# Selective scan: decays in PSUM, one scan per channel block, rows of B repeated by DMA

## Time and profile before

| | us |
|---|---|
| median of 3 runs (2569.35 to 2579.36) | 2578.05 |
| span of the profiled execution | 2572.3 |
| busy in the span: PE / DVE / ACT / POOL | 2086.2 / 1681.1 / 1183.6 / 616.8 |
| first scan starts / last scan starts | 1400.8 / 1833.4 |
| window 1400.8 to 1700 (299.2 long): PE / DVE / ACT / POOL busy | 257.8 / 293.2 / 286.0 / 184.8 |
| 1500 to 1700: granted TensorE clock | 1.00 |
| window 1300 to 1390 (90 long): DVE / ACT busy | 64.4 / 59.3 |
| transposes of the turn (L3669), mean of one | 0.279 |
| GpSimd's product dt*u, 512 columns (L3843), mean of one | 3.7 |
| the split of the rows on VectorE (L3349 to L3354), mean of one | 0.41 to 0.68 |

### The profile page before, as it was taken

The page is one execution under the profiler, slowest core; times in us unless marked ns, Lnnn a source line. Parts: engine busy times, 40 slices in busy tenths (PEclk is TensorE's granted clock), DMA queues, the critical chain, the costliest instruction groups (busy, mean ns, idle before and its releaser), DMA issues. The chain is left out here.

```text
span 2572.3 us, 29406 instructions
## 1 busy us (share of the span) xinstructions
PE 2086.2 (81%) x10565; PEld 1317.0 (51%) x10565; DVE 1681.1 (65%) x2882; ACT 1183.6 (46%) x1873; POOL 616.8 (24%) x578
## 2 busy tenths in 40 slices
PE   6997898792799979879694888888798989283885
PEld 4665567681233336767531444444475654261574
DVE  5553454426767845622387999999875767858775
ACT  3443322001456653311156999999932236312340
POOL 2554121211322103012002556575201200000100
PEclk9998998796899998979896999999899989696896
DMA  1002202234953100124310000000031000000001
GB/s 50 2 2 73 99 1 99 89 128 117 125 76 59 16 22 1 59 94 161 101 49 17 1 1 1 1 1 1 34 103 38 1 0 1 0 8 22 1 1 39
DMA packets 88804, 108.68 MB, mean 42 GB/s; under 512 B 14367, under 2 KB 79788, under 8 KB 87629
## 3 DMA queue, kind: packets, MB, share of 16 engines
q1 hardware_dynamic: 80366, 94.18, 14.2%
q0 software_dynamic: 2880, 7.48, 0.8%
q10 hardware_dynamic: 5408, 5.07, 0.7%
HBM read 79.70 MB, written 27.00 MB: 41 GB/s over the span
## 5 line engine op out<-in xcount | busy, mean ns | idle before, releaser
L3749 DVE TENSOR_TENSOR_SCAN l2s_h<-l2w_aw 128x2048 f32<-128x2048 f32 x64 | 290.1, 4533 | 5.3 <-ACT l2s_rs L3872 5.2
L3677 PE MATMUL l2s_big<-g_xn,g_ident 128*128 128x512 f32 x512 | 259.6, 609 | 5.3 <-ACT l2s_dt L3876 4.1
L3836 POOL TENSOR_SCALAR l2w_aw<-l2w_aw 128x2048 f32<-128x2048 f32 x64 | 209.0, 3265 | 141.5 <-DVE l2w_aw L3741 136.2
L591 DVE TENSOR_REDUCE l1at_nm<-l1at_s 128x1 f32<-128x512 f32 x256 | 161.9, 684 | 66.7 <-PE l1at_s L441 65.9
L3669 PE MATMUL l2s_c_ps<-g_ident,l2s_h 128*128 128x128 f32 x1024 | 149.3, 279 | 55.3 <-ACT g_xn L3865 36.9
L3669 PEld LDWEIGHTS l2s_c_ps<-g_ident,l2s_h 128*128 128x128 f32 x1024 | 117.8, 142 | 145.9 <-issue 86.3
L691 ACT ACTIVATE g_xn<-l1at_s 128x512 f32<-128x512 f32 x256 | 143.6, 598 | 84.0 <-PE l1at_s L465 83.3
L3865 ACT ACTIVATE g_xn<-l2s_c_ps,l2s_ct 128x512 f32<-128x512 f32 x256 | 163.0, 688 | 16.2 <-PE l2s_c_ps L3669 16.0
L3858 ACT ACTIVATE l2w_aw<-l2s_dt,l2w_A 128x2048 f32<-128x2048 f32 x64 | 128.3, 2005 | 0.0
L3677 PEld LDWEIGHTS l2s_big<-g_xn,g_ident 128*128 128x128 f32 x512 | 82.3, 191 | 81.8 <-ACT g_xn L3865 58.9
L441 PE MATMUL l1at_s<-l1at_ks,l1at_qs 96*128 96x512 bf16 x256 | 96.8, 388 | 24.9 <-DMA l1at_ks<-l1at_parts 15.3
(11 more groups left out here) (866 smaller groups left out, 4866.8 us busy)
## 6 DMA issues: line engine op xcount, KB each, us to landing
l1f_w<-in_L_ffn_w_dram SPq DMA_DIRECT2D x16, 1024.0 KB, 6.4
l0f_w<-L_ffn_experts_inter_dram SPq DMA_DIRECT2D x7, 1024.0 KB, 5.3
l0f_w<-n_L_ffn_experts_out_dram SPq DMA_DIRECT2D x7, 1024.0 KB, 10.8
l1at_qs<-l1at_parts SPq DMA_DIRECT2D x18, 256.0 KB, 8.6
l1at_ks<-l1at_parts SPq DMA_DIRECT2D x18, 256.0 KB, 19.5
expert_rows<-g_zeros SPq DMA_DIRECT2D x1, 4096.0 KB, 12.4
rows<-g_xn SPq DMA_DIRECT2D x8, 512.0 KB, 9.7
l0f_back<-expert_rows SPq DMA_DIRECT2D x8, 512.0 KB, 8.2
```

The lines of the kernel that those rows point to most:

```text
L591: V.tensor_reduce(nm[:, s % 2, qts[0]:qts[-1] + 1, r], s1[:, u % 3, 0:len(qts) * KEYS].rearrange("p (q k) -> p q k", k=KEYS), AX, ALU.max, ...
L3677: nc.tensor.matmul(acc[:, tb, :], ident[:], hCT[:, tb, :], start=n == 0, stop=n == NST - 1).then_inc(acc_done, 1)
L3749: V.tensor_tensor_scan(out=h_all[:, i % 2].rearrange("p c t -> p (c t)"), data0=dA[:, i % 2].rearrange("p c t -> p (c t)"), data1=wd[:, i ...
L3836: nc.gpsimd.tensor_scalar(wd[:, i % 3], wd[:, i % 3], 10.0, -10.0, ALU.min, ALU.max).then_inc(clipped, 1)
```

```diff
@@ -3377,15 +3378,18 @@
                 clear()
             convolve(0)
             convolve(1)
-            split(0)
+            if exact:
+                split(0)
             convolve(2)
-            split(1)
+            if exact:
+                split(1)
             add_parts(0)
             convolve(3)
-            split(2)
-            if not exact:
+            if exact:
+                split(2)
+                split(3)
+            else:
                 first_product()
-            split(3)
             for b in range(1, BATCH):
                 add_parts(b)
         program()
@@ -3408,7 +3412,11 @@
         def take_rows(b):
             act.wait_ge(xd_ready, b + 1)
             if b:
-                act.wait_ge(split_read, b)
+                if exact:
+                    act.wait_ge(split_read, b)
+                else:
+                    act.wait_ge(rows_stored, 16 * b)
+                    act.wait_ge(ct_ready, b)
                 act.wait_ge(dt_ps_ready, b)
             E.copy(xd, c_ps[0:NX, b % 2, :]).then_inc(xd_copied, 1)
 
@@ -3468,7 +3476,12 @@
             for b in range(BATCH):
                 sp.wait_ge(z_done, b * C4 + C4)
                 sp.dma_start(gate_dram[b:b + 1].rearrange("b p c t -> p (b c) t"), gate).then_inc(z_stored, 16)
+                if not exact:
+                    sp.wait_ge(xd_copied, b + 1)
+                    sp.dma_start(rows_dram[b], xd[0:NST]).then_inc(rows_stored, 16)
             sp.wait_ge(z_stored, 16 * BATCH)
+            if not exact:
+                sp.wait_ge(rows_stored, 16 * BATCH)
         program()
 
 
@@ -3599,28 +3612,33 @@
         program()
 
 
-def scan_fast(block, G, nc, c, T, ps, w, hmax, gate_dram, dims, exact, flag_f, flag, follow):
+def scan_fast(block, G, nc, c, T, ps, w, hmax, gate_dram, rows_dram, dims, exact, flag_f, flag, follow):
 
 
     x, ident, xn = c["x"], c["ident"], c["xn"]
     winT, wxT, woutT, cols, conv_w, A, sel = w
-    acc, b_ps, t_ps = ps
+    acc, dA_ps, t_ps = ps
     DI, NST, TAPS, C4, NX = dims
-    u_all, dt_all, dtu, xd3, h_all = (T[n] for n in ("u", "dt", "dtu", "xd3", "h"))
-    dA, wd = T["aw"][:, 0:2], T["aw"][:, 2:5]
-    seen = T["rs"][:].rearrange("p (c t) -> p c t", c=C4)
+    u_all, dt_all, dtu, h_all = (T[n] for n in ("u", "dt", "dtu", "h"))
+    wd = T["aw"][:, 0:3]
+    brow = T["aw"][:, 3:5]
+    ROWS, STRIDE, CUT = 4, 6, C4 - 1
     products = (dtu[:], xn[:, 0:8, :].rearrange("p a b -> p (a b)").rearrange("p (c t) -> p c t", c=C4))
     hCT = xn[:, 8:16, :].rearrange("p a b -> p (a b)").rearrange("p (n t) -> p n t", t=DI)
     WIDE = [P, C4, SEQ]
     N = BATCH * NST
     ct = T["ct"]
-    brow_ready, w_ready, clipped, dA_made, dA_ready, h_ready, t_ready, hC_ready, acc_done, y_copied, dtu_next, checked = (G.sem(n) for n in (
-        "brow_ready", "w_ready", "clipped", "dA_made", "dA_ready", "h_ready", "t_ready", "hC_ready", "acc_done", "y_copied", "dtu_next", "checked"))
+    w_made, clipped, cut_clipped, dA_ready, h_ready, t_ready, hC_ready, acc_done, y_copied, dtu_next, checked = (G.sem(n) for n in (
+        "w_made", "clipped", "cut_clipped", "dA_ready", "h_ready", "t_ready", "hC_ready", "acc_done", "y_copied", "dtu_next", "checked"))
+    rows_even, rows_odd = G.sem("rows_even"), G.sem("rows_odd")
+
+    def scanned(i, k):
+        return C4 * i + k + 1
 
     def turn_use(i, tb):
         return QT * i + tb
 
-    yT, d_ps, y_all = acc, b_ps, dt_all
+    yT, d_ps, y_all = acc, dA_ps, dt_all
     done, gate = h_all, xn[:].rearrange("p a b -> p (a b)").rearrange("p (b c t) -> p b c t", b=2, c=C4)
     D_PAR, LN_G, LN_B = 2, 3, 4
     st = G.sb("st", [P, TILES, 6])
@@ -3655,16 +3673,11 @@
 
     @block.tensor
     def _(pe):
-        def b_row(i):
-            if i >= 2:
-                pe.wait_ge(w_ready, i - 1)
-            nc.tensor.matmul(b_ps[:, i % 2, :], sel[:, i % NST, :], xd3[:, i // NST, :], start=True, stop=True).then_inc(brow_ready, 1)
-
         def turn(i, tb):
             b, r = i // NST, turn_use(i, tb)
             if r >= 2:
                 pe.wait_ge(hC_ready, r - 1)
-            pe.wait_ge(h_ready, i + 1)
+            pe.wait_ge(h_ready, scanned(i, C4 - 1))
             for k in range(C4):
                 ins = nc.tensor.transpose(t_ps[:, r % 2, k * P:(k + 1) * P], h_all[:, i % 2, k, tb * P:(tb + 1) * P], ident[:])
             ins.then_inc(t_ready, 1)
@@ -3676,20 +3689,11 @@
             pe.wait_ge(hC_ready, QT * i + tb + 1)
             nc.tensor.matmul(acc[:, tb, :], ident[:], hCT[:, tb, :], start=n == 0, stop=n == NST - 1).then_inc(acc_done, 1)
 
-        for i in range(3):
-            b_row(i)
         for i in range(N):
-            if i + 3 < N:
-                b_row(i + 3)
-            if i:
-                gather(i - 1, 2)
-                gather(i - 1, 3)
-            turn(i, 0)
-            turn(i, 1)
-            turn(i, 2)
-            gather(i, 0)
-            turn(i, 3)
-            gather(i, 1)
+            for tb in range(QT):
+                turn(i, tb)
+                if turn_use(i, tb) >= 2:
+                    gather(*divmod(turn_use(i, tb) - 2, QT))
         gather(N - 1, 2)
         gather(N - 1, 3)
 
@@ -3731,30 +3735,43 @@
     def _(dve):
         V = nc.vector
 
-        def drive(i):
-            b = i // NST
-            if i and i % NST == 0:
-                dve.wait_ge(dtu_next, C4 * b)
-            dve.wait_ge(brow_ready, i + 1)
-            if i >= 3:
-                dve.wait_ge(h_ready, i - 2)
-            V.tensor_tensor(wd[:, i % 3], products[b % 2], b_ps[:, i % 2, None, :].to_broadcast(WIDE), ALU.mult).then_inc(w_ready, 1)
-
-        def scan(i):
-            dve.wait_ge(clipped, i + 1)
-            dve.wait_ge(dA_ready, i + 1)
-            if i >= 2:
-                dve.wait_ge(t_ready, turn_use(i - 2, QT - 1) + 1)
-                dve.wait_ge(checked, 2 * (i - 1))
-            V.tensor_tensor_scan(out=h_all[:, i % 2].rearrange("p c t -> p (c t)"), data0=dA[:, i % 2].rearrange("p c t -> p (c t)"),
-                                 data1=wd[:, i % 3].rearrange("p c t -> p (c t)"), initial=0.0, op0=ALU.mult, op1=ALU.add).then_inc(h_ready, 1)
-
-        drive(0)
-        drive(1)
+        def scan(i, k):
+            dve.wait_ge(dA_ready, scanned(i, k))
+            if k == 0:
+                dve.wait_ge(clipped, i + 1)
+                if i >= 2:
+                    dve.wait_ge(t_ready, turn_use(i - 2, QT - 1) + 1)
+            if k == CUT:
+                dve.wait_ge(cut_clipped, i + 1)
+            V.tensor_tensor_scan(out=h_all[:, i % 2, k, :], data0=dA_ps[:, (C4 * i + k) % 2, :], data1=wd[:, i % 3, k, :], initial=0.0,
+                                 op0=ALU.mult, op1=ALU.add).then_inc(h_ready, 1)
+
+        def clip(i):
+            dve.wait_ge(w_made, i + 1)
+            V.tensor_scalar(wd[:, i % 3, CUT], wd[:, i % 3, CUT], 10.0, -10.0, ALU.min, ALU.max).then_inc(cut_clipped, 1)
+
+        def check(i):
+            dve.wait_ge(h_ready, scanned(i, C4 - 1))
+            V.tensor_reduce(hmax[:, i:i + 1], h_all[:, i % 2, :, 0:SEQ:STRIDE], mybir.AxisListType.XY, ALU.max,
+                            apply_absolute_value=True).then_inc(checked, 1)
+
+        def next_product(i):
+            b, k = i // NST + 1, i % NST - 8
+            if b < BATCH and 0 <= k < C4:
+                if k == 0 and b >= 2:
+                    dve.wait_ge(w_made, (b - 1) * NST)
+                V.tensor_tensor(products[b % 2][:, k], dt_all[:, b, k], u_all[:, b, k], ALU.mult).then_inc(dtu_next, 1)
+
         for i in range(N):
-            if i + 2 < N:
-                drive(i + 2)
-            scan(i)
+            scan(i, 0)
+            if i:
+                check(i - 1)
+            scan(i, 1)
+            clip(i)
+            scan(i, 2)
+            next_product(i)
+            scan(i, 3)
+        check(N - 1)
 
         def statistics(p):
             b0, b1 = PARTS[p]
@@ -3774,15 +3791,14 @@
             V.scalar_tensor_tensor(out=mean[:, lo:hi], in0=mean[:, lo:hi], scalar=-1.0, in1=rstd[:, lo:hi], op0=ALU.mult, op1=ALU.mult).then_inc(stats_ready, 1)
 
         def watch():
-            dve.wait_ge(checked, 2 * N)
+            dve.wait_ge(checked, N)
             ch.step(V.tensor_reduce(flag_f[:, 0:1], hmax[:], AX, ALU.max))
-            V.tensor_scalar(flag_f[:, 1:2], flag_f[:, 0:1], EXP_70, None, ALU.is_gt).then_inc(bad, 1)
+            V.tensor_scalar(flag_f[:, 1:2], flag_f[:, 0:1], H_SEEN, None, ALU.is_gt).then_inc(bad, 1)
 
         def mix(b):
             dve.wait_ge(skip_ready, b + 1)
             if b == 0:
                 dve.wait_ge(t_ready, QT * N)
-                dve.wait_ge(checked, 2 * N)
             if b >= 2:
                 dve.wait_ge(delta_ready, (b - 1) * 2)
             for k in range(C4):
@@ -3832,15 +3848,17 @@
     @block.gpsimd
     def _(pool):
         for i in range(N):
-            pool.wait_ge(w_ready, i + 1)
```

(80 more changed lines are left out.)

## The result

The changed kernel is slower: 2588.82 us (median of 18 runs) against 2574.93 us, a ratio of 1.0052 with a 95% interval of 1.004 to 1.0065, or 13 to 14 us. I had predicted 2558 us and a gain. The time lies inside my range of 2532 to 2592 us, but that is the width of the range: the change went the other way.

The account below looks back on a forecast made before the run. It took a 6.4 us dependency path per round, longer than any engine's work, as the bound: 64 x 6.4 = 410, plus 7 and 2, is 419 for 437 (-18); with -6, -2, +6, total -20, near 2558 us, range 2532 to 2592.

Parts of the forecast that it names:

- Decays in PSUM free GpSimd from the scans: Scan stage: with decays in PSUM, GpSimd's clip, 5.94 us when started under a scan, should run on beside it.
- Clip of a quarter, 0.43 us: VectorE's new round: clipping a quarter takes 0.43 us, within 5.9 us for scans, clip and sampled maximum.
- some 5.8 with the stretches in which VectorE's clip and maximum hold it: GpSimd's round: product and three quarters of the clip take 5.2 us, some 5.8 with waits on VectorE.
- GpSimd's product, 3.8 us: GpSimd's round: the product takes 3.8 us, twice the 1902 ns of 1024 columns.
- The longest path, 6.4 us: Each round: last scan, transposes, weighing, decay, hand-overs, then three scans and the clip: 6.4 us, with the maximum hidden.
- Products dt*u on VectorE, 12 x 0.6 = 7 us: Scan stage: 12 products moved to VectorE add 0.6 us each, 7 us in all.
- The split leaves VectorE, -6 us: Input part: splits leave VectorE, 12 us busy and about half on the path, saving 6 us.
- Start +6, end -2: First rows by DMA and GpSimd's slower start add 6 us; dropping ScalarE's last check saves 2.
- a collision with the product and rounds of 7.2 us: Scan stage: GpSimd's product still collides with VectorE's scans and clip, its round 7.2 us, about 2598 us; slower 0.17.
- 0.57, a quarter of the 2.0 us of 2048 columns plus 70 ns: ScalarE's round: each of four decays takes about 0.57 us, within 5.0 us with four weighings.
- the sampled maximum: VectorE's round: the sampled maximum takes 0.5 us and hides in the gap of the longest path.

## Why the prediction was wrong

The main cause: the quarter of the clip that moved to VectorE cannot run while GpSimd's long product (dt*u times a row of B, 4.55 us) runs. It takes 0.40 us alone, 1.64 us in the median and 79.9 us in 64 rounds instead of 26. In the second half of the stage this closes a ring: GpSimd starts a product when a round's last scan frees a buffer, VectorE starts the clip 3.2 us later and has it only 0.2 to 0.3 us after the product's end, and two scans of together 2.3 us must follow before the next buffer is free. That is a round of 7.16 us, where the kernel before has 6.83 on average. With that clip left out the scan stage took 398.2 us instead of 446.7, and the kernel 0.984 of the one before; with it put back on GpSimd and nothing else changed, the stage took 425.0 us and the kernel 0.997 (0.9942 to 0.9991). So without the shared clip this change would have been a gain, if a small one. Of the 33 us between forecast and outcome 28 lie in the stage and 6 in the splits of the rows; start and end all but cancel.

- **Decays in PSUM free GpSimd from the scans: right.** Before, a clip started under a scan took 5.94 us. After, GpSimd's clip takes 1.52 us and its product 4.55 us beside four scans that keep their 1.2 us each. I had read the standing still as a matter of a scan with two SBUF operands and did not ask how long GpSimd would hold VectorE's other instructions in turn.
- **Clip of a quarter, 0.43 us: the step that failed.** The work was sized right (0.40 us), the wait was left out. I had counted a wait only on GpSimd's side, "some 5.8 with the stretches in which VectorE's clip and maximum hold it". It is VectorE that waits, as its clip comes second in 54 of 64 rounds (1.64 us in the median instead of 0.40), and the product takes 4.55 us beside the maximum, against 4.49 with VectorE idle. That the clip stands depends on its form: one that clips from above only and writes its maximum too is slower alone, 0.66 us instead of 0.40, but took no longer in the same place under the product, and the stage fell from 446.7 to 422.4 us.
- **GpSimd's product, 3.8 us: mis-sized.** I doubled the 1.90 us of 1024 columns. 2048 columns, with one row repeated for four blocks, took 4.49 us even before anything else ran on VectorE. With 3.8 us the ring would have been 3.8 + 0.2 + 2.3 + 0.1 = 6.4 us instead of 7.16, an estimate from the same terms. So the ring's loss stands on both, on the wait and on the longer product: with a product of the size that I had put, a standing clip would have left the round where I forecast it.
- **The longest path, 6.4 us from the last scan of a round to that of the next: the wrong path.** Its first part held: from the last scan's end to the second scan's start it took 2.11 us in the median (I said 2.17). The scans were smaller: they started 1.13 us after one another, where I had put 1.25; my own rate, 2.08 ns a column plus 150 ns, gives 1.22 (the 150 ns were my estimate; 1.21 us for 512 columns and 4.42 for 2048 make it 2.09 ns a column plus 0.14 us). With a clip of 0.40 us the path would be 5.9 us, an estimate from these terms, and GpSimd's product and clip, 6.2 us, are then the longest: without VectorE's clip GpSimd set the pace with 6.18 us a round. With the standing clip's 1.6 us the path is some 7.2 us, the measured round. Where the clip is one scan later and takes 0.40 us, the round is 6.28 us.
- **Products dt*u on VectorE, 12 x 0.6 = 7 us: mis-sized where they meet GpSimd.** They took 0.81 us in 11 cases and 3.87 in one. With the clip one scan later 7 of them took 1.95 us and one 4.99, and leaving them out shortened that stage by 23 us.
- **The split leaves VectorE, -6 us: wrong.** The splits took 12.1 us of VectorE, and its wait for ScalarE before the last additions rose from 10.3 to 21.9 us: nearly all the time that was taken off it became idle time, as ScalarE's chain sets the end of the input part.
- **Start +6, end -2: right in sign**, +3.8 and -0.9.

I had named the way to the other side: a collision with the product and rounds of 7.2 us, giving 2598 us. That is the round found in the second half of the stage, but I had given all of "slower" 0.17. The scans did not collide; the clip, with the product at its real 4.55 us, was enough.

The gain was limited in any case: GpSimd's product and clip alone make 6.2 us a round against 6.83 before, and with VectorE's clip left out the stage was 38.8 us shorter than before.

## What to carry to other kernels

When work moves to GpSimd, go through every instruction that stays on VectorE and ask whether it can run beside it: here scans with one operand in PSUM (1.2 us) and a reduction (0.76 us) did, a clip from SBUF to SBUF (1.64 us in the median, 0.40 alone) and a product of two SBUF operands (3.87 us once, 0.68 alone) did not. The short instruction that had to wait cost the rest of the long one, so compare an offload by the round it gives and not by busy time; moving a quarter of the clip, 0.4 us of work, off the engine that seemed full made the stage 21.7 us longer than leaving it there. If such an instruction must stay, place it where the long one has ended (0.40 us here), or take a slower form that does not wait (0.66 us).

## What the runs showed of the hardware

- GpSimd's multiply of 2048 fp32 columns took 4.55 us in the median (4.49 the shortest, 4.86 the longest), of 1024 columns 1.90 in another layer, of 512 columns 1.27 us with the products back on GpSimd: not in proportion.
- VectorE's clip of 512 fp32 columns ended 0.28 to 0.40 us after GpSimd's product whenever it was started under it, 54 of 54 in the changed kernel; the form that clips from above only and writes its maximum took 0.66 + 0.08 us, 0.65 to 0.67 in the 61 of 64 that were started under the product. A product of two SBUF operands on VectorE that was started under GpSimd's product or clip ended 0.54 or 0.55 us after it, 12 of 12.
- The other order cost GpSimd time: with the products dt*u back on GpSimd, one clip of VectorE's was started 0.04 us before a product of GpSimd's; the clip took 0.40 us and the product 4.75.
- A decay of 512 columns from SBUF to PSUM took ScalarE 0.69 us, where I had put 0.57, a quarter of the 2.0 us of 2048 columns plus 70 ns that no trace shows; the sampled maximum of 344 columns took VectorE 0.76 us, where I had estimated 0.5.
